# A graph layer whose h W is formed token-major ahead of the weighted sums

## The diff under test

In the graph layer `wh` forms h W token-major, in the split format, and VectorE adds a bias row that was spread over all partitions at setup, into a plain 32-bit tile. The scores become plain 32-bit products with 64 output rows each (two boards of a 128-token tile in the two halves of the array's columns), and only a board's own keys are multiplied. The weighted sums (`av`) become plain 32-bit products with 64 contracted rows each (two boards in the two halves of the array's rows), and their relu is the input of `ha`. `a`, `ah`, `hp` and the copy of h (`h`) go. `e` is evicted once, in 32 bits, heads 0 and 2 by ScalarE and 1 and 3 by VectorE. ScalarE writes one more copy of h transposed, unsplit (`hT_f`). The addition of `ha` to x goes from GpSimd to VectorE. The masks of adjacency lose their zero blocks. The buffers are laid out anew, and all four rows of `ORDER` are new (lags 45, 41, 44, 36 for 49, 57, 48, 46).

```diff
-E_BANKS, HEAD_BANKS, G_BANKS, HAT_BANKS = (2, 3, 0, 1), (3, 1), (0, 1), (3, 2)
+E_BANKS, WH_BANKS, S2_BANKS, AV_BANKS = (2, 3, 0, 1), (2, 3, 2, 3), (0, 1), ((0, 1), (2, 3))
+HA_BANKS, G_BANKS, HAT_BANKS = (0, 1), (2, 3), (0, 1)
...
-                    + [("h", L2, 0), ("s2", L2, 0), ("s2", L2, 1), ("a", L2, 0), ("a", L2, 1), ("ah", L2, 0), ("ah", L2, 1),
-                       ("hp", L2, 0), ("hp", L2, 1), ("ha", L2, 0), ("hp", L2, 2), ("ha", L2, 1), ("hp", L2, 3),
-                       ("hf", L2, 0), ("ha", L2, 2), ("ha", L2, 3), ("hf", L2, 1), ("hat", L2, 0), ("hat", L2, 1),
-                       ("g", L2, 0), ("g", L2, 1), ("sum", L2, 0)])
+                    + [("wh", L2, 0), ("wh", L2, 1), ("s2", L2, 0), ("s2", L2, 1), ("wh", L2, 2), ("wh", L2, 3),
+                       ("av", L2, 0), ("av", L2, 1), ("ha", L2, 0), ("ha", L2, 1), ("hf", L2, 0), ("hat", L2, 0),
+                       ("hat", L2, 1), ("hf", L2, 1), ("g", L2, 0), ("g", L2, 1), ("sum", L2, 0)])
...
+                elif k == "wh":
+
+                    t, pair = divmod(i, 2)
+                    if t == 0:
+                        pe.wait_ge(sm[("e_act", "e_dve")[i]], v.two[0])
+                    else:
+                        pe.wait_ge(sm["wh_sb"], v.four[i - 2])
+                    m = M_W + 2 * pair
+                    split3(bank(s, WH_BANKS[i]),
+                           [(HT[s][:, 0, c, t * P:t * P + P], HT[s][:, 1, c, t * P:t * P + P],
+                             WHI[:, m:m + 2, c, :], WLO[:, m:m + 2, c, :]) for c in range(DC)]).then_inc(sm["wh_ps"], 1)
                 elif k == "s2":
...
+                        for b in range(NB):
+                            t, e = divmod(b, 2)
+                            mm(bank(s, S2_BANKS[t])[:, 0:TOK], SELR[:, 3 + e, :], R4[s][:, b * TOK:b * TOK + TOK],
+                               e == 0, False)
                     for c in range(DC):
...
+                        for e in range(2):
+                            b = 2 * i + e
+                            last = mm(bank(s, S2_BANKS[i])[SQ * e:SQ * e + SQ, 0:TOK], HTF[s][:, c, b * SQ:b * SQ + SQ],
+                                      E[s][:, c, b * TOK:b * TOK + TOK], False, c == DC - 1)
+                    last.then_inc(sm["s2_ps"], 1)
+                elif k == "av":
+
+                    pe.wait_ge(sm["wh_sb"], v.four[2 * i + 1])
                     if i == 0:
...
+                        pe.wait_ge(sm["tanh"], v.two[1])
+                    pe.wait_ge(sm["at_f"], v.two[i])
+                    alone(pe)
+                    for m in range(H2 * DC):
+                        h = m // DC
+                        for e in range(2):
+                            last = mm(bank(s, AV_BANKS[i][e])[:, m * SQ:m * SQ + SQ],
+                                      WH[s][SQ * e:SQ * e + SQ, i, m * P:m * P + P],
+                                      A[s][SQ * e:SQ * e + SQ, i, h * SQ:h * SQ + SQ], True, True)
+                    last.then_inc(sm["av_ps"], 1)
...
+                elif k == "e" and i % 2 == 1:
+                    dve.wait_ge(sm["e_ps"], v.four[i])
                     for oc in range(DC):
...
+                        last = ts(e_view(s, oc, i), e_bank(s, E_BANKS[i], oc), CVEC[:, oc, i:i + 1], None, ALU.add)
+                    last.then_inc(sm["e_dve"], 1)
+                elif k == "wh":
+                    t, pair = divmod(i, 2)
+                    at = slice(pair * 512, pair * 512 + 512)
+                    dve.wait_ge(sm["wh_ps"], v.four[i])
+                    tt(WH[s][:, t, at], bank(s, WH_BANKS[i]), BWB[:, at], ALU.add).then_inc(sm["wh_sb"], 1)
...
+                elif k == "av":
+                    for e in range(2):
+                        dve.wait_ge(sm["ct_hi"], v.four[2 * i + e])
+                        stt(ct_view(CTL[s], i, e), av_bank(s, i, e), 0.0, ct_view(CTH[s], i, e).bitcast(F32),
+                            ALU.max, ALU.subtract).then_inc(sm["ct_lo"], 1)
                 elif k == "hat":
+                    if i == 0:
+
+                        dve.wait_ge(sm["ha_sb"], v.two[1])
+                        tt(X[s][:, :], X[s][:, :], F[s][:, 0:512], ALU.add).then_inc(sm["x_ha"], 1)
```

More of the change, by code:

```diff
@@ L79, in constants @@
             c[rows, at:at + SQ] = np.where(masks[HEADS_AT[0][pair][half]], 0, MASKED)
-    c[:, C_ONES + np.array([0, 1, 32])] = 1
-    c[0:4, C_SEL1:C_SEL1 + P] = 0
+    c[0:2, C_SELB:C_SELB + P] = 1
     c[2:4, C_SEL1:C_SEL1 + P] = 1
@@ L88, in constants @@
         c[rows, C_HEADS + rows - part] = 1
-        c[rows, C_RT:C_RT + P] = 1
+        for half in range(2):
+            at = C_RT + P * half + SQ * half
+            c[rows, at:at + SQ] = 1
     c[:, C_HALF] = -0.5
@@ L95 @@
 H_BANKS, O_BANKS, Y_BANKS = (0, 3), (2, 0), (2, 3)
-E_BANKS, HEAD_BANKS, G_BANKS, HAT_BANKS = (2, 3, 0, 1), (3, 1), (0, 1), (3, 2)
+E_BANKS, WH_BANKS, S2_BANKS, AV_BANKS = (2, 3, 0, 1), (2, 3, 2, 3), (0, 1), ((0, 1), (2, 3))
+HA_BANKS, G_BANKS, HAT_BANKS = (0, 1), (2, 3), (0, 1)
 ORDER = {
[5 rows of a table removed]
-    "act": (57, (
[4 rows of a table removed]
-    "dve": (48, (
[4 rows of a table removed]
-    "pool": (46, (
[4 rows of a table removed]
[5 rows of a table added]
+    "act": (41, (
[4 rows of a table added]
+    "dve": (44, (
[4 rows of a table added]
+    "pool": (36, (
[4 rows of a table added]
 }
@@ L159, in build @@
         ROWS = sb("bias_rows", [P, H2 * D], F32R)
-        SELR = sb("sel_rows", [P, 4, P], F32R)
+        SELR = sb("sel_rows", [P, 5, P], F32R)
+        BWB = sb("w_bias", [P, H2 * D], F32)
         CF = sb("consts", [P, P + SQ + 1 + H2], F32)
@@ L180, in build @@
             ADJ8.append(sb(f"adj8_{s}", [P, TOK], U8))
-            ADJT8.append(sb(f"adjT8_{s}", [P, TT, 2, SQ], U8))
+            ADJT8.append(sb(f"adjT8_{s}", [P, TT, SQ], U8))
             SMALL.append(sb(f"small{s}", [P, 72], F32))
@@ L194, in build @@
         T1 = RAWM[:, R_WT:R_WT + H2, :, :]
-        RAWR = sb("raw_rows", [P, H2 * D], F32, scope)
+        RAWR = BWB
         RAWRH = HT[0][:, :, :, :].rearrange("p j c k -> p (j c k)")
         RAWC = sb("raw_consts", [P, CST], F32, scope)
[L198 to L201, removed]
+        A1 = XN[0][:, 0:DC * H2].rearrange("p (c h) -> p c h", c=DC)
+        S0M = XN[0][0:RH, 16:16 + H2]
+        BPAD = XN[1][:, 0:DC * RH].rearrange("p (c r) -> p c r", c=DC)
+        UPAD = XN[1][:, P:P + DC * RH].rearrange("p (c r) -> p c r", c=DC)
         scope.close()
         scope = ExitStack()
-        Q, K, V, PR, PTS, OT, R4 = ([] for _ in range(7))
+        Q, K, V, PR, PTS, OT = ([] for _ in range(6))
         for s in range(SLOTS):
@@ L211, in build @@
             OT.append(sb(f"oT{s}", [P, 2, DC, TOK], F32R, scope))
-            sb(f"pad_a{s}", [P, 1536], F32, scope)
-            R4.append(sb(f"row_terms{s}", [P, 1024], F32R, scope))
-            sb(f"pad_b{s}", [P, 2048], F32, scope)
+            sb(f"pad_a{s}", [P, 3840], F32, scope)
         scope.close()
         scope = ExitStack()
-        WIDE, AT, F, RS, CT = ([] for _ in range(5))
+        E, WH, R4, A, HTF, RS, F = ([] for _ in range(7))
         for s in range(SLOTS):
-            WIDE.append(sb(f"wide{s}", [P, 2, DC, TOK * H2], F32R, scope))
-            AT.append(sb(f"aT{s}", [P, 2, TT, 512], F32R, scope))
-            F.append(sb(f"f{s}", [P, 1024], F32, scope))
-            RS.append(sb(f"rs{s}", [P, TOK * H2], F32R, scope))
-            CT.append(sb(f"cT{s}", [P, 2, 512], F32R, scope))
+            E.append(sb(f"e{s}", [P, DC, TOK * H2], F32, scope))
+            WH.append(sb(f"wh{s}", [P, TT, H2 * D], F32, scope))
+            R4.append(sb(f"row_terms{s}", [P, TOK * H2], F32R, scope))
+            sb(f"pad_b{s}", [P, 1024], F32, scope)
+            A.append(sb(f"aT{s}", [P, TT, H2 * SQ], F32, scope))
+            HTF.append(sb(f"hTf{s}", [P, DC, TOK], F32, scope))
+            RS.append(sb(f"rs{s}", [P, TOK], F32R, scope))
+            F.append(sb(f"f{s}", [P, 1024], F32, scope))
+        scope.close()
+        scope = ExitStack()
+        CTH, CTL, HATT = ([] for _ in range(3))
+        for s in range(SLOTS):
+            CTH.append(sb(f"ct_hi{s}", [P, H2 * DC, TOK], F32R, scope))
+            HATT.append(sb(f"hatT{s}", [P, 2, 512], F32R, scope))
+            sb(f"pad_c{s}", [P, 1024], F32, scope)
+            CTL.append(sb(f"ct_lo{s}", [P, H2 * DC, TOK], F32R, scope))
+            sb(f"pad_d{s}", [P, 2304], F32, scope)
         scope.close()
@@ L235, in o_view, with e_view, ct_view, av_bank @@
             return PS[:, 4 * s + O_BANKS[c]:4 * s + O_BANKS[c] + 2, 0:P].rearrange("p e (t q) -> p t e q", q=SQ)
-        def e_view(s, part, oc, h):
-            return WIDE[s][:, part, oc, :].rearrange("p (b h q) -> p b h q", h=H2, q=SQ)[:, :, h, :]
+        def e_view(s, oc, h):
+            return E[s][:, oc, :].rearrange("p (b h q) -> p b h q", h=H2, q=SQ)[:, :, h, :]
         def e_bank(s, b, oc):
             return bank(s, b)[:, oc * TOK:oc * TOK + TOK].rearrange("p (b q) -> p b q", q=SQ)
```

(198 more changed lines are left out.)

15 lines of the change are left out of this document (8 added, 7 removed), and 34 rows, old and new, of the table ORDER.

## What the kernel has to compute

```
Wh = jnp.einsum('bni,hoi->bhno', h, W) + bW[None, :, None, :]
e = jnp.einsum('bhno,hop->bhnp', Wh, attn)
scores = jnp.einsum('bhnp,bhmp->bhnm', e, Wh)
A_mat = jnp.tanh(jnp.where(adj[:, None, :, :], scores, 0.0))
hp = jax.nn.relu(jnp.einsum('bhnm,bhmo->bhno', A_mat, Wh))
cat = jnp.transpose(hp, (0, 2, 1, 3)).reshape(hp.shape[0], hp.shape[2], -1)
ha = cat @ A_w.T
hf = h @ fc_w.T
coeff = jax.nn.sigmoid(hf @ g1_w.T + ha @ g2_w.T + gbias)
return hf * coeff + ha * (1.0 - coeff)
```

## The kernel as it stood

| what | value |
|---|---|
| time, median of 3 (lowest, highest) | 2185.01 us (2180.72, 2186.92) |
| the profiled execution: its time, its span | 2187.6 us, 2185.4 us |
| TensorE clock granted, mean | 0.972 |
| one turn of both slots, 1000 to 1132 us: TensorE busy | 122.59 us of 132.00 |
| the same: VectorE, ScalarE busy | 90.78 us, 72.39 us |
| chain that ended last, by engine | PE 61%, issue 16%, DVE 13%, ACT 4%, POOL 4% |

### Its profile

How to read it: one execution, slowest core, us unless ns; L and a number is a source line. 1 busy time by engine, 2 the same in 40 slices (tenths; PEclk the granted TensorE clock), 3 DMA queues, 4 the chain that set the end, 5 groups by cost and what they waited for, 6 DMA issues and landing times.

```text
span 2185.4 us, 53025 instructions
## 1 busy us (share of the span) xinstructions
PE 1998.1 (91%) x21228; PEld 1805.9 (83%) x21228; DVE 1444.6 (66%) x3769; ACT 1151.1 (53%) x3862; POOL 192.0 (9%) x203
## 2 busy tenths in 40 slices
PE   6699999999999999999999999999999999999997
PEld 5588888888888888888888888888888888888886
DVE  3376676676676666667666667667667666666763
ACT  3354555554554555554555555555455455555452
POOL 0000011001011100001100001100100110000100
PEclk8699999999999999999999999999999999999998
DMA  5000000000000000000000000000000000000000
GB/s 179 1 2 12 12 12 11 11 2 12 12 12 12 11 2 12 12 12 12 11 2 12 12 12 12 11 11 2 12 12 12 12 11 2 12 12 12 11 6 5
DMA packets 40607, 30.28 MB, mean 14 GB/s; under 512 B 15664, under 2 KB 40240, under 8 KB 40432
## 3 DMA queue, kind: packets, MB, share of 16 engines
q1 hardware_dynamic: 40432, 27.48, 4.4%
HBM read 19.08 MB, written 8.39 MB: 13 GB/s over the span
## 4 chain that ended last, share of the span: by engine, by line
PE 61%; issue 16%; DVE 13%; ACT 4%; POOL 4%; DMA 2%; SPq 0%; DVEq 0%; POOLq 0%; ACTq 0%
PE ps L440 55%; PE ps L508 4%; POOL small L413 3%; DVE small L934 2%; DVE xn L952 2%; PE ps L584 2%; ACT probs L791 1%; DVE x L1031 1%; DMA x<-x 1%; DVE wide L1056 1%; DVE f L1065 1%; DVE small L941 1%; POOL x L426 1%; DVE aT L873 1%; ACT f L827 1%
## 5 line engine op out<-in xcount | busy, mean ns | idle before, releaser
L440 PE MATMUL ps<-hT,w_hi 128*128 128x256 f32 x2560 | 499.8, 287 | 8.1 <-ACT hT L766 7.9
L440 PEld LDWEIGHTS ps<-hT,w_hi 128*128 128x128 f32 x2560 | 412.0, 190 | 22.1 <-ACT hT L766 16.7
L791 ACT ACTIVATE probs<-probs,small 128x64 f32<-128x64 f32 x1024 | 341.9, 338 | 33.5 <-DVE small L1012 31.4
L440 PE MATMUL ps<-hT,w_lo 128*128 128x256 f32 x1280 | 336.8, 284 | 0.0
L440 PE MATMUL ps<-w_hi,hT 128*128 128x256 f32 (+1 forms) x1024 | 249.0, 312 | 0.0
L440 PEld LDWEIGHTS ps<-hT,w_lo 128*128 128x128 f32 x1280 | 243.6, 190 | 2.7
L413 POOL TENSOR_TENSOR small<-small,consts 128x2 f32<-128x2 f32 x128 | 88.6, 692 | 1717.1 <-DVE small L944 1717.1
L440 PE MATMUL ps<-wide,w_hi 128*128 128x256 f32 x1024 | 213.2, 285 | 0.2
L440 PE MATMUL ps<-w_hi,oT 128*128 128x256 f32 x768 | 185.5, 307 | 28.1 <-DVE oT L873 28.1
L791 ACT ACTIVATION_READ_ACCUMULATOR probs<-probs,small 128x1 f32 x1024 | 195.1, 191 | 0.0
L440 PEld LDWEIGHTS ps<-w_hi,hT 128*128 128x128 f32 x1024 | 175.3, 188 | 8.4
(11 more groups left out here) (123 smaller groups left out, 4341.6 us busy)
## 6 DMA issues: line engine op xcount, KB each, us to landing
raw_mats<-mats SPq DMA_DIRECT2D x8, 1024.0 KB, 11.9
x<-x SPq DMA_DIRECT2D x32, 256.0 KB, 2.9
out<-xn SPq DMA_DIRECT2D x32, 256.0 KB, 3.0
adj<-adjq SPq DMA_DIRECT2D x64, 16.0 KB, 2.0
adjT<-adjt SPq DMA_DIRECT2D x64, 8.0 KB, 2.1
raw_consts<-board_consts SPq DMA_DIRECT2D x1, 451.5 KB, 3.1
raw_rows<-rows SPq DMA_DIRECT2D x1, 256.0 KB, 4.6
bias_cols<-cols SPq DMA_DIRECT2D x1, 6.0 KB, 3.1
```

Of the source, the lines that this page charges most:

```text
L440: return nc.tensor.matmul(o, lhsT, rhs, start=start, stop=stop, skip_group_check=True)
L791: last = fn(p, p, ACT.Exp, bias=ROWMAX[s][:, row:row + 1], accum_out=ROWSUM[s][:, row:row + 1])
```

## Measured

New time over old: 0.9478, so faster.

The changed kernel takes 2068.7 us (median of 4, 2066.8 to 2073.55) where the kernel before took 2182.89 us in the same runs: a ratio of 0.9478, 95% interval 0.9454 to 0.9503. That is 114 us less.

What follows compares the result with a forecast made beforehand. TensorE was taken to bound the kernel where the change acts: 2185 us, less 128 us of products, plus 20 us of new gaps, gives about 2077 us. Range 2015 to 2150 us; faster 0.88, within 0.3% 0.04, slower 0.08.

Steps and rivals of the forecast that it cites:

- TensorE bounds, and the time follows its work: Graph layer: TensorE, busy 1998.1 of 2185.4 us, runs with hardly a gap, so its time per four-board group, 32 times, counts.
- The products removed take 13.8 us per group: TensorE per group: scores 3.3 us, row sums 0.9, weighted sums of h 2.8, W with its bias row 6.8.
- The products added take 9.8 us, so 128 us are saved: TensorE per group: h W, scores and weighted sums, 9.1 to 11 us, 9.8 likely; 4 us saved per group.
- the 277 and 140 ns at setup: Prices read for plain 32-bit products: 277 ns for 128x128 by 256 columns, 140 ns or less with a single column.
- the 20 ns on a quarter of the array: Price read for plain products of 64x64 by 64 columns: one every 20 ns, 32 in about 0.65 us.
- The 5.7 us for h W: TensorE per group: h W was counted as 24 split-format products of 512 columns, 5.7 us.
- Half-array products run side by side: Scores about 1.1 us per group if paired, 2.2 if not; weighted sums 1.8 to 2.6 us if two run together.
- the way named for a slower end: Half-array products don't overlap, each reloading weights at about 140 ns; waits grow by 40 us: 2205 us; slower given 0.08.
- 20 us of new waits: TensorE has less work to cover the other slot's softmax waits, and the turns are unproven: 20 us of new gaps.
- The addition of `ha` to x costs VectorE about 0.7 us per group: VectorE adding x costs it about 0.7 us per group, yet it loses most splitting work and doesn't become the bound.
- The new order of turns is unproven: The engines' new order of turns was a doubt, counted with the softmax waits in the 20 us of new gaps.

## Review

### Why the prediction was right in its number, and where its steps missed

The main cause of the 114 us is TensorE's work in the graph layer, which bounds the kernel: its changed products take 12.2 us per group instead of 14.2, 65 us over 32 groups, read start to start over the two traces. The other 50 us are 35 us less idle time of TensorE and 15 us less lost to the lower clock. Forecast were 2077 us, measured 2068.7, but two steps missed and a third was left out: the products were put 63 us too low, the idle time came out 55 us below what was counted, and the clock gave 15 us that it had not counted. That these nearly cancel is luck; that the time fell is not.

- **TensorE bounds, and the time follows its work.** Right. With the scores' products all put on one half of the array (which leaves half the scores out, with the same products in number and size), their stage went from 1.87 to 3.60 us per group, 55 us over 32 groups, and the time rose by 77 us, the rest at a lower granted clock (0.968 for 0.978).
- **The products removed take 13.8 us per group.** Right: 14.2 us over the trace.
- **The products added take 9.8 us, so 128 us are saved.** This step failed; they take 12.2 us and save 65 us. The price was misread. A plain 32-bit product is two instructions in the trace (16 instructions for the 8 products of the scores, 64 for the 32 of the sums), and the 277 and 140 ns at setup and the 20 ns on a quarter of the array, taken as prices of a product, are those of an instruction. The setup rows also ran at a granted clock of 0.79; at 1.00 an instruction on half the columns alone took 225 ns. The scores take 1.87 us where 1.1 were counted, the sums 3.86 us where 1.8 to 2.6 were: their 60 ns lie within the 55 to 80 ns that were counted, but 64 times and not 32. The 5.7 us for h W were right (5.76).
- **Half-array products run side by side.** Right, and the change stands on it. With the products of the sums issued one half of the array behind the other, their 32 instructions took 3.31 us instead of 1.93 and the kernel 2278.6 us, slower than before; with the scores on one half it took 2145.6 us. (That order of the sums also puts neighbours into one PSUM bank where two alternated; whether that has a part in it was not separated. The scores keep one bank in either case.) So the way named for a slower end, half-array products that do not overlap, was real: 6.6 us for the sums of a group where it said 4.5, and a time above its 2205 us, because the granted clock fell to 0.922 as well, which the prediction had not counted at all. The Trainium skill says in "TensorEngine Tiling (Array Packing)", under Key Properties, that different tiles can load weights and multiply in parallel, and under Theoretical Speedup that a dimension of at most 64 gives up to 2 times. The traces agree: 1.7 times for the halves of the rows (3.31 to 1.93 us) and 1.9 times for those of the columns (3.60 to 1.87 us).
- **20 us of new waits.** This step failed, in its sign: the idle time of TensorE fell by 35 us. The waits for the softmax did grow (47.5 to 58.6 us), which was the reason given, and those for the split of h by 4 us; the waits for the normalized x fell from 47.6 to 16.9 us, and the 9.1 us of waits for the split weights went.
- **The addition of `ha` to x costs VectorE about 0.7 us per group.** Right as a price (0.69 us), but its worth was put at nothing. In the kernel before, moved alone, it changed nothing (2183.2 us, ratio 0.9996, interval 0.9982 to 1.001): TensorE's waits for the normalized x fell by 15.5 us, and up to 13 us more went to the lower clock. In the changed kernel, put back on GpSimd, it cost 55 us: 29 us of idle time of TensorE, 22 of them because GpSimd's fixed order held the other slot's normalization behind it, and up to 16 us of lower clock. So its worth lies in the turns it stands in.
- **The new order of turns is unproven.** That was the right doubt, but it was priced only within the 20 us: with the old turns carried over to the new steps the changed kernel took 2306.3 us, 238 us more, with 139.7 us of waits for the softmax and a clock of 0.921. Alternating halves in the sums and turns laid out for the shorter list are both needed; with either one taken away as in these runs, the same arithmetic is slower than the kernel before.

Open stays how the 35 us of idle time divide between the shorter chain of steps, the addition's move and the new turns, since these were not separated without harm to one another, and why the clock was granted as it was in each run.

### What to carry to other kernels

Before a row of the trace is used as a price, count its instructions against what the code issues: one product may be two of them, and its price is then twice that of the row. See too which clock was granted where the price is read. When products on parts of the array are added, issue neighbours on different parts, and check start to start that they overlap. And when engines run in fixed merged orders, a change of the steps' lengths and a change of the merging are one change; take an estimate of waits from neither alone.

### What the runs showed of the hardware

- A stretch in which TensorE was never idle was followed by the lower clock: with the halves of the array in turn, two stages of 3.4 us on one half at a time at a granted clock of 1.00 were followed by a stretch at 0.53. Behind the sums of all 32 groups it was 0.50 to 0.58 there, and 1.00 in the changed kernel. By span times (1 - clock) that kernel lost up to 177 us to the clock, the changed kernel up to 46 us. In the changed kernel a lower stretch came behind waits, 1.47 us for the softmax and 0.52 us more.
- Four instructions in a row on one half of the columns cost next to nothing (1.93 us for 16, and 1.87 us with the halves alternating product by product), while 16 on one half took 3.60 us.
- A GpSimd addition of 1272 ns stretched a VectorE normalization that started 0.08 us behind it to 1349 ns, where it takes 410 ns. Timeline of the kernel before, with the two normalizations of a group in one row:

```profile
1055.52 1.27 POOL L426 TENSOR_TENSOR x<-x,f 128x512 f32<-128x512 f32 x1
1055.60 1.67 DVE L952 TENSOR_SCALAR xn<-x,small 128x256 f32<-128x256 f32 x2 [0.80 <-POOL small L413]
```

With the addition on VectorE the mean of all normalizations fell from 522 to 411 ns. The Trainium skill says in "SBUF — State Buffer", under SBUF: two separate sides, that VectorE in a 2-port mode and GpSimd share a port pair that one holds for its whole instruction while the other blocks. The trace agrees in that the normalization ended only 0.15 us behind the addition's end, here and in the 30 other places where the two met; which mode VectorE was in, no run here shows.
